# A transformer layer on eight cores: layer-norm multiply moved to GpSimd, squares and row statistics moved in VectorE's order

**Trace summary.** How to read it: one execution, slowest core, us unless ns; L and a number is a source line. 1 busy time by engine, 2 the same in 40 slices (tenths; PEclk the granted TensorE clock), 3 DMA queues, 4 the chain that set the end, 5 groups by cost and what they waited for, 6 DMA issues and landing times.

```text
span 2000.6 us, 31780 instructions; the slowest of 8 cores (1981.7 to 2000.6 us)
## 1 busy us (share of the span) xinstructions
PE 1618.7 (81%) x12000; PEld 1118.7 (56%) x12000; DVE 591.7 (30%) x1295; ACT 438.4 (22%) x905; POOL 84.5 (4%) x154
## 2 busy tenths in 40 slices
PE   0000699999997598989989899899998998989978
PEld 0000244344443266867768677676686776867757
DVE  0000433333321334142341432413424234142220
ACT  0000133232232131231312313223032231221311
POOL 1000000000000000000000000000000000000000
PEclk9999799999999698989989889898898998989989
DMA  9999222212000407345263462533724427335153
GB/s 152 158 124 111 43 43 37 36 39 38 22 27 19 132 36 221 107 116 156 95 194 106 117 186 93 164 124 99 213 91 141 135 94 214 106 106 166 46 169 127
DMA packets 90003, 220.22 MB, mean 110 GB/s; under 512 B 4592, under 2 KB 70128, under 8 KB 72192
## 3 DMA queue, kind: packets, MB, share of 16 engines
q1 hardware_dynamic: 78000, 184.59, 29.8%
q0 software_dynamic: 11856, 33.59, 12.4%
HBM read 226.58 MB, written 33.55 MB: 130 GB/s over the span
## 4 chain that ended last, share of the span: by engine, by line
PE 55%; DVE 7%; issue 4%; DMA 1%; DVEq 0%; ACT 0%; SPq 0%; ACTq 0%
PE PB L661 23%; PE PB L686 22%; PE PB L602 4%; DVE tmp L613 2%; PE PB L535 1%; PE PB L548 1%; PE PB L537 1%; PE PB L454 1%; DVE ln L616 1%; DMA qb<-qsc 1%; PE PB L509 1%; DVE x L626 0%; PE PB L514 0%; DVE qz L562 0%; DMA w2t<-w2bf 0%
## 5 line engine op out<-in xcount | busy, mean ns | idle before, releaser
L661 PE MATMUL PB<-ln,w_sb 128*128 128x256 bf16 x4096 | 453.8, 273 | 27.2 <-DVE ln L616 26.5
L686 PE MATMUL PB<-hT,w2t 128*128 128x256 bf16 x4096 | 451.7, 273 | 5.7 <-ACT hT L671 2.1
L686 PEld LDWEIGHTS PB<-hT,w2t 128*128 128x128 bf16 x4096 | 398.4, 98 | 58.9 <-issue 12.8
L661 PEld LDWEIGHTS PB<-ln,w_sb 128*128 128x128 bf16 x4096 | 367.5, 97 | 113.7 <-issue 32.6
L671 ACT ACTIVATE hT<-PB,b1c_sb 128x256 bf16<-128x256 f32 x512 | 242.8, 474 | 441.3 <-PE PB L661 440.8
L332 PE MATMUL PAkv<-wqkv_sb,lnx 128*128 128x512 bf16 x1024 | 223.7, 381 | 0.0
L694 DVE SCALAR_TENSOR_TENSOR outb<-PB,b2c_sb,x 128x256 f32<-128x256 f32 x128 | 61.9, 484 | 412.5 <-PE PB L686 412.5
L234 PE MATMUL PAst<-xa,ones 128*1 128x512 bf16 x64 | 18.5, 440 | 196.7 <-DMA xa<-xT 196.7
L332 PEld LDWEIGHTS PAkv<-wqkv_sb,lnx 128*128 128x128 bf16 x1024 | 100.0, 98 | 125.7 <-issue 7.4
L602 PE MATMUL PB<-attnT,wproj_sb 128*128 128x256 bf16 x1024 | 158.7, 321 | 10.7 <-DVE x L626 9.7
L602 PEld LDWEIGHTS PB<-attnT,wproj_sb 128*128 128x128 bf16 x1024 | 111.9, 114 | 59.5 <-issue 29.5
(11 more groups left out here) (90 smaller groups left out, 875.3 us busy)
## 6 DMA issues: line engine op xcount, KB each, us to landing
w2t<-w2bf SPq DMA_DIRECT2D x128, 1024.0 KB, 6.6
xb<-xT SPq DMA_DIRECT2D x16, 1024.0 KB, 13.8
outT<-outb SPq DMA_DIRECT2D x16, 1024.0 KB, 7.2
w_sb<-w POOLq DMA_DIRECT2D x1, 8192.0 KB, 99.4
w2bf<-w2r POOLq DMA_DIRECT2D x8, 1024.0 KB, 150.9
xa<-xT POOLq DMA_DIRECT2D x8, 1024.0 KB, 12.3
qsc<-qout SPq DMA_DIRECT2D x64, 128.0 KB, 2.2
qb<-qsc SPq DMA_DIRECT2D x16, 512.0 KB, 15.7
```

The lines of the kernel that those rows point to most:

```text
L661: f1_mm = nc.tensor.matmul(PB[w % 2][:, 0:NB], w1_sb[:, c, w * 128:(w + 1) * 128], ln2[:, c, :], start=(c == 0), stop=(c == CK - 1))
L686: f2_mm = nc.tensor.matmul(PB[2 + d % 2][:, 0:NB], w2t[:, d % NW2BUF, w, :], hT[:, w, :], start=(w == 0), stop=(w == WK - 1))
```

**Old kernel.**

| what | value |
|---|---|
| times of the kernel before | 1990.37 and 2101.53 us |
| profiled execution, time | 2001.72 us |
| profiled execution, span (slowest core) | 2000.6 us |
| spans of the eight cores | 1981.7 to 2000.6 us |
| TensorE matmul busy | 1618.7 us (81%) |
| VectorE busy | 591.7 us (30%) |
| ScalarE busy | 438.4 us (22%) |
| GpSimd busy | 84.5 us (4%) |
| mean granted TensorE clock, slowest core | 0.931 |

**Computes.**

```python
qkv = layernorm(x) @ w_qkv.T
q, k = relu(q), relu(k)                    # per head, D = 64
z = 1.0 / (einsum('bhd,bhdn->bhn', k.sum(-1), q) + eps)
context = einsum('bhdn,bhen->bhde', v, k)
out = einsum('bhde,bhen->bhdn', context, q) * z
x = x + out @ w_proj.T + b_proj
h = relu(layernorm(x) @ w1 + b1)           # 1024 -> 4096
x = x + h @ w2 + b2                        # 4096 -> 1024
```

**Patch.** In the second phase:

- The multiply of the second layer norm (x1 times the broadcast 1/std) goes from VectorE to GpSimd. As its operand lay in PSUM, VectorE first copies the broadcast row into the SBUF tile rbcB. The product goes to one of two tmp2 buffers; VectorE still does the add.
- The casts and squares of x1 (emit_squaresB) are issued after both feed-forward layers instead of before them.
- The row statistics (emit_rowpre2) are issued on VectorE after the second of the eight scalings of q instead of before the first.
- The q blocks are kept two deep instead of three, and each is loaded one round ahead instead of two.
- The denominators' reciprocal is taken in place; ztmp goes.

```diff
-            qb = SBB("qb", [128, 3, CK, NB_B], BF16)
+            qb = SBB("qb", [128, 2, CK, NB_B], BF16)
-            tmp2 = SBB("tmp2", [128, NB_B], F32)
+            tmp2 = SBB("tmp2", [128, 2, NB_B], F32)
-            ztmp = SBB("ztmp", [16, NB_B], F32)
+            rbcB = SBB("rbcB", [128, NB_B], F32)
...
-                    if b + 2 < NBB:
-                        t = b + 2
+                    if b + 1 < NBB:
+                        t = b + 1
                         WG(nc.sync, s_qz, 8 * b)
-                        s_qb[t % 3].inc(nc.sync.dma_start(
-                            qb[:, t % 3, :, :], qsc_r[:, :, t * NB:(t + 1) * NB]), 16)
+                        s_qb[t % 2].inc(nc.sync.dma_start(
+                            qb[:, t % 2, :, :], qsc_r[:, :, t * NB:(t + 1) * NB]), 16)
...
-                if b >= 1:
-                    emit_rowpre2(b - 1)
...
                         s_qz.inc(nc.vector.tensor_tensor(
-                            qz[:, c, :], qb[:, b % 3, c, :], PB[2 + c % 2][:, 0:NB], ALU.mult))
+                            qz[:, c, :], qb[:, b % 2, c, :], PB[2 + c % 2][:, 0:NB], ALU.mult))
+                        if c == 1 and b >= 1:
+                            emit_rowpre2(b - 1)
                         if c == CK - 1 and b >= 1:
                             emit_negm2(b - 1)
                 if b == NBB:
+                    emit_rowpre2(b - 1)
                     emit_negm2(b - 1)
...
+                    WG(nc.vector, s_mmbc2, 2 * bb + 1)
+                    s_rbc2.inc(nc.vector.tensor_copy(rbcB[:, :], PB[4][:, 0:NB]))
...
                 def emit_pass2(bb, k):
                     if k == 0:
+                        WG(nc.gpsimd, s_rbc2, bb + 1)
+                        WG(nc.gpsimd, s_lnx2, 8 * bb)
+                    else:
+                        WG(nc.gpsimd, s_lnx2, 8 * bb + k)
+                    s_pa2.inc(nc.gpsimd.tensor_tensor(
+                        tmp2[:, k % 2, :], x1[:, bb % 2, k, :], rbcB[:, :], ALU.mult))
+                    if k == 0:
                         WG(nc.vector, s_mmbc2, 2 * bb + 2)
                         WG(nc.vector, s_mmf1, 32 * bb)
-                    else:
-                        WG(nc.vector, s_lnx2, 8 * bb + k)
-                    s_pa2.inc(nc.vector.tensor_tensor(
-                        tmp2[:, :], x1[:, bb % 2, k, :], PB[4][:, 0:NB], ALU.mult))
                     WG(nc.vector, s_pa2, 8 * bb + k + 1)
                     s_lnx2.inc(nc.vector.tensor_tensor(
-                        ln2[:, k, :], tmp2[:, :], PB[5][:, 0:NB], ALU.add))
+                        ln2[:, k, :], tmp2[:, k % 2, :], PB[5][:, 0:NB], ALU.add))
...
-                if b < NBB:
-                    emit_squaresB(b)
...
                 if b < NBB:
+                    emit_squaresB(b)
                     emit_statsB(b)
```

More of the change, by code:

```diff
@@ L97, in build_nc @@
         s_xb = [S(f"s_xb{r}") for r in range(3)]
-        s_qb = [S(f"s_qb{r}") for r in range(3)]
+        s_qb = [S(f"s_qb{r}") for r in range(2)]
         s_w2 = [S(f"s_w2_{r}") for r in range(NW2BUF)]
@@ L111, in build_nc @@
         s_mz1 = S("s_mz1"); s_zl = S("s_zl")
-        s_rhl = S("s_rhl"); s_rhl2 = S("s_rhl2")
+        s_rhl = S("s_rhl"); s_rhl2 = S("s_rhl2"); s_rbc2 = S("s_rbc2")
         allsems = []
@@ L439, in emit_zchain @@
                 WG(nc.vector, s_mmzd, b2 + 1)
-                s_vch.inc(nc.vector.tensor_scalar(ztmp[:, :], PB[0][0:16, 0:NB], EPS_Z, None, ALU.add))
+                s_vch.inc(nc.vector.tensor_scalar(zrow[:, :], PB[0][0:16, 0:NB], EPS_Z, None, ALU.add))
                 WG(nc.vector, s_vch, s_vch.n)
-                s_vch.inc(nc.vector.reciprocal(zrow[:, :], ztmp[:, :]))
+                s_vch.inc(nc.vector.reciprocal(zrow[:, :], zrow[:, :]))
                 WG(nc.vector, s_vch, s_vch.n)
@@ L450, in emit_zden @@
                     if c == 0:
-                        WG(nc.tensor, s_qb[b2 % 3], 16 * (b2 // 3 + 1))
+                        WG(nc.tensor, s_qb[b2 % 2], 16 * (b2 // 2 + 1))
                         WG(nc.tensor, s_hev, 32 * (b2 - 2) + 31)
                         WG(nc.tensor, s_aev, 8 * (b2 - 1) + 7)
-                    zd_mm = nc.tensor.matmul(PB[0][0:16, 0:NB], ksmat[:, c, :], qb[:, b2 % 3, c, :],
+                    zd_mm = nc.tensor.matmul(PB[0][0:16, 0:NB], ksmat[:, c, :], qb[:, b2 % 2, c, :],
                                              start=(c == 0), stop=(c == CK - 1))
@@ L466, in build_nc @@
                             xb[:, t, :, :], xT_r[:, :, t * NB:(t + 1) * NB]), 16)
-                    for t in range(3):
+                    for t in range(2):
                         s_qb[t].inc(nc.sync.dma_start(
```

**Estimate beforehand.** The prediction took TensorE's matmuls to bound the second phase, with waits only in the seam. From 1997 us it added 56 for the squares and 6 for the normalisation, last block included: 2059 us, range 2032 to 2088.

**Effect.** The edit cost 2.7% of the run time.

| what | before | after |
|---|---|---|
| median of all runs | 2024.66 us (8 runs) | 2046.76 us (10 runs) |
| ratio | 1 | 1.0266, 95% interval 1.0252 to 1.028 |
| profiled execution, time | 2001.72 us | 2046.46 us |
| TensorE matmul busy, slowest core | 1618.7 us | 1650.3 us |
| VectorE busy | 591.7 us | 528.3 us |

The change costs 2.66%. Both medians include executions in which the cores of one die ran at a lower clock; all ratios here leave such executions out on both sides, and without them the timed executions of the kernel before took 1990 to 1995 us.

The account below looks back on a forecast made before the run.

Parts of the forecast that it names:

- the seam after the second layer: Between the second feed-forward layer and the next block's first, some 24 us: the only place TensorE waits; the change acts there.
- the squares, 3.7 us per block, 56 in all: Behind the last output eviction, ahead of the statistics matmuls: TensorE waits for them, 3.7 us more in each of 15 blocks.
- strongest case against itself: Not slower, 2013 us: squares at 0.41 each (44 us in all), projection and normalisation 1.9 us sooner per block (-28).
- the multiply on GpSimd, -0.4 to +0.8 us per block: Second phase's normalisation: rounds of 1.37 to 1.52 us, eight in 11.0 to 12.2 against 11.4; in all about +3 us.
- forecast as 3: Last block's normalisation: no projection there hides the longer GpSimd round, which adds 3 us.
- row statistics, put at 0: Behind the second scaled query on VectorE: they only change places with two 0.42 us operations, cost 0.
- One half, cheaper squares: In the seam: squares without GpSimd beside them take only 0.41 us each, 44 us in all.
- The other half: Projection and normalisation: a relieved VectorE lets them end 1.9 us sooner in each block, -28 us.

**Why the prediction was right, and which of its terms were not.**

**The main cause.** The change is 2.66% slower mainly because it puts the squares of x1 on VectorE's queue behind the last output eviction of the second feed-forward layer, while TensorE needs them at once, ahead of everything else of the next block. With this move alone in the kernel before, the time rose by 1.84% (2034.29 us); with it alone undone in the changed kernel, the ratio to the kernel before fell from 1.0266 to 1.0087; with the squares placed into a 3.0 us gap between two evictions of the same layer, it fell to 1.0066. The statistics matmuls lasted 3.68 us instead of 1.40 in every middle block: 2.28 of the 3.18 us that a block grew by. The other parts alone are small: the multiply on GpSimd (with the shallower query buffer) +0.43%, the row statistics +0.23%. The three add up to 2.50%.

**Right: where the time goes.** The prediction said that the seam after the second layer would be stretched by the squares, and that this would carry nearly the whole loss. It forecast 2059 us; the changed kernel's median is 2046.76. That the total came so near is in part luck: the squares were put 22 us too high, and some 12 us that the forecast had at nothing (0.64 us per block in the attention, 0.20 in the first feed-forward layer) made up for half of it. With the squares alone at their measured size its sum would have been about 2037 us, near the low end of its range, 2032.

**Mis-sized: the squares, 3.7 us per block, 56 in all.** They cost 2.28, some 34 in all. The forecast added their old duration, 4.17 us for eight, to the end of the last eviction. But in that old place they ran beside GpSimd's casts of the same tile. Moved behind the evictions, long after the casts, the eight take 2.76 us, and the same sum with 2.76 gives 2.28. The forecast's strongest case against itself had seen this and allowed 0.41 us for each square; the pace is 0.345.

**Right: the multiply on GpSimd, -0.4 to +0.8 us per block.** A round, one GpSimd multiply and one VectorE add in turns, was estimated at 1.37 to 1.52 us and takes 1.39; the multiply was put at 0.65 to 0.8 and takes 0.724. The normalisation takes 11.90 us against 11.80, as the new round replaces one of nearly the same length: VectorE's multiply, add and residual had followed each other every 1.25 us. In the last block there is no residual, and rounds were 1.05 us: eight of 1.39 instead make 2.7 us, forecast as 3, and the stretch grew by 2.8.

**Missed: row statistics, put at 0.** Moving them alone made the attention stretch, from the end of the statistics matmuls to the first projection matmul, 0.48 us longer (10.81 to 11.29) and the kernel 0.23% slower. The forecast judged it as an exchange of two short operations on VectorE. It left out ScalarE, which does the next steps of the row statistics ahead of its copies of the attention's output: in a block with a high clock the first copy started 1.0 us later and TensorE waited 0.96 us for it, so that blocks whose mean granted clock was 0.75 or more took 10.95 us instead of 9.70. At the low clock the stretch hardly changed (11.32 to 11.37).

The squares moved alone also lengthen the attention, to 11.18 us, but in another way: the mean granted clock over the stretch falls from 0.66 to 0.60, and no block reaches 0.75. Why the clock holds longer in some blocks was not isolated.

**Missed: the clock in layer 1.** In the four kernels with the multiply on GpSimd in turns with the adds, some first layers take about 30.9 us instead of 29.3 (14 of 112 in the changed kernel), 0.16 to 0.25 us per block in the mean; the four kernels without this have none. The windows of the changed kernel, core 1, where such a layer begins at 1305.34 (columns: busy of TensorE, its weight loads, VectorE, ScalarE and GpSimd, then the granted clock, DMA share, GB/s):

```profile
1303.00:1305.00 2.00, 0.88 (x8) 0.54 (x6) 1.15 (x3) 0.00 (x0) 0.89 (x2) 1.00 0.00 0
1305.00:1307.00 2.00, 1.66 (x9) 1.23 (x10) 0.48 (x2) 0.00 (x0) 1.32 (x4) 0.63 0.00 0
1307.00:1309.00 2.00, 2.00 (x12) 1.37 (x11) 0.00 (x0) 0.59 (x2) 1.48 (x5) 0.52 0.00 0
```

TensorE was busy for 0.88 of the 2 us while it waited for the last adds, and then the clock fell to half as the layer began. When the multiply may run ahead, layer 1 is back at 29.33 us in the mean.

**The strongest case against the forecast: one half came true, the other was withheld.** The prediction named how the change could end not slower, at 2013 us. One half, cheaper squares, came true and more. The other half was a VectorE relieved of the multiply that lets the normalisation end 1.9 us sooner per block. The changed kernel gets nothing of that. Its multiply for chunk k waits for the add of chunk k-1 although there are two product buffers, so GpSimd and VectorE work in turns, and the relief is spent on waiting. With the multiply waiting for the add of chunk k-2 instead, and the squares as late as in the changed kernel, the normalisation took 9.39 us instead of 11.90 and the kernel came to 1.0026 of the kernel before. So the loss has one main cause, and a gain that nearly covers it was withheld by one wait.

**What stays open.** The three parts alone make 2.50% and the whole 2.66%; the intervals don't separate the two. The query buffer two deep was never run without the multiply on GpSimd, so its own share is not known. Squares not waited for and multiply ahead were not tried together.

**What to carry to other kernels.**

Work that nobody waits for becomes costly when it is moved to the place just ahead of its consumer. Look for what the next stage waits for last, and put such work into a gap between two operations that another engine paces. When work moves to a second engine with two buffers, check that the wait lets the producer be one step ahead; with a wait on the step just before, the two engines take turns and the second buffer is idle. When a moved operation is priced by its old row, ask what ran beside it there. And when a short operation changes place in one queue, follow its result through the queues of the other engines.

**What the runs showed of the hardware.**

- VectorE's squares (two SBUF operands) and GpSimd's casts slow each other. Side by side eight squares take 4.17 us and eight casts 4.41; apart 2.76 and 2.81 (median of one square 610 ns against 418, of one cast 586 against 400; kernel before, and the kernel with only the squares moved). The Trainium skill, page "SBUF — State Buffer", section "Who interferes with whom", says that a VectorE instruction with two SBUF inputs contends with a GpSimd instruction that reads SBUF. The trace agrees. The Trainium skill, same page, section "SBUF: two separate sides", says that whichever of such two starts first has the ports for its whole instruction and the other is blocked. As an estimate from the times apart, a full taking of turns would need 2.76 + 2.81 = 5.57 us; both were through in about 4.4, so here the exclusion is not complete.
- GpSimd's multiply of two f32 tiles of 128x256 takes 724 ns, its cast of one 400, when nothing runs beside the cast. VectorE did the same multiply with one operand in PSUM in 410 in the kernel before. The Trainium skill, page "GPSIMD Engine Reference", section "3.1 Elementwise — side-by-side cycle accounting", gives a ratio of 1.96 between the engines for a two-input operation on a longer row; here it is 724 / 410 = 1.77.
- The granted clock of TensorE can fall just as a dense stage begins: in the changed kernel TensorE had been busy for 0.88 of 2 us at a clock of 1.00, and as the first feed-forward layer began the clock was 0.63 and then 0.52 in windows of 2 us, that is, down to 1.2 of 2.4 GHz. Such a layer took 1.6 us longer.
